# Attention with routed experts: a phase of the shared PSUM bank for the turned outputs, and the value sums moved by two units

**Trace summary.** The page is one execution under the profiler, slowest core; times in us unless marked ns, Lnnn a source line. Parts: engine busy times, 40 slices in busy tenths (PEclk is TensorE's granted clock), DMA queues, the critical chain, the costliest instruction groups (busy, mean ns, idle before and its releaser), DMA issues.

```text
span 797.0 us, 13641 instructions
## 1 busy us (share of the span) xinstructions
PE 566.7 (71%) x4004; PEld 436.1 (55%) x4004; DVE 534.4 (67%) x1424; ACT 420.2 (53%) x869; POOL 368.2 (46%) x416
## 2 busy tenths in 40 slices
PE   0344986995999999999981029898898989992000
PEld 0232654663666566566541029888888888881000
DVE  1722563676685858678578867777777777771897
ACT  5123663465575647467550018887777877881000
POOL 8410221066452534444446724766766676674000
PEclk9997695579575858579575559999999999997555
DMA  4999898799766554659112345888778787834885
GB/s 110 236 241 213 223 245 198 198 253 258 199 158 128 126 144 137 156 128 275 61 59 90 112 156 177 272 275 271 254 264 264 259 267 251 284 128 147 330 308 218
DMA packets 68881, 160.88 MB, mean 202 GB/s; under 512 B 12441, under 2 KB 32943, under 8 KB 66784
## 3 DMA queue, kind: packets, MB, share of 16 engines
q1 hardware_dynamic: 47024, 98.75, 43.4%
q0 software_dynamic: 19632, 59.43, 24.8%
q10 hardware_dynamic: 2176, 2.10, 0.8%
HBM read 90.34 MB, written 74.07 MB: 206 GB/s over the span
## 4 chain that ended last, share of the span: by engine, by line
PE 42%; DMA 26%; issue 8%; DVE 8%; SPq 8%; ACT 4%; POOL 3%; POOLq 0%; ACTq 0%; DVEq 0%
DMA X<-x_rows 13%; PE ST L1245 12%; PE OX L1262 10%; PE SC L1231 7%; DMA ACC<-y_rows 4%; DVE OT L1020 4%; SPq L428 4%; PE SC L1394 4%; DMA k_scr<-KS 3%; POOL x_rows L626 3%; DMA KP<-k_scr 2%; DMA y_rows<-PE_T,IDX 2%; PE ST L1380 2%; ACT PE_T L1176 2%; PE ST L1406 2%
## 5 line engine op out<-in xcount | busy, mean ns | idle before, releaser
L730 DVE TENSOR_REDUCE MX<-SC 128x4 f32<-128x1024 f32 x128 | 155.0, 1220 | 117.6 <-PE SC L1231 117.6
L1082 ACT ACTIVATE PE_T<-ST 128x512 f32<-128x512 f32 x256 | 139.2, 598 | 168.0 <-PE ST L1245 166.9
L670 POOL DMA_INDIRECT y_rows<-PE_T,IDXE x128 | 127.1, 993 | 88.1 <-ACT PE_T L1176 37.5
L626 POOL DMA_INDIRECT x_rows<-XN,IDX x128 | 125.0, 977 | 76.9 <-DVE IDX L787 41.5
L1245 PE MATMUL ST<-QC,KP 80*128 80x256 f32 x512 | 131.2, 387 | 10.3 <-ACT PE_T L1082 10.1
L1231 PE MATMUL SC<-KP,QC 32*128 32x256 f32 x512 | 82.9, 413 | 69.9 <-issue 27.3
L1394 PE MATMUL SC<-XTP,WP 128*128 128x320 f32 x768 | 124.7, 312 | 0.0
L1245 PEld LDWEIGHTS ST<-QC,KP 80*128 80x128 f32 x512 | 95.3, 254 | 40.3 <-issue 24.6
L1394 PEld LDWEIGHTS SC<-XTP,WP 128*128 128x128 f32 x768 | 114.7, 190 | 0.1
L1231 PEld LDWEIGHTS SC<-KP,QC 32*128 32x128 f32 x512 | 51.6, 248 | 113.7 <-issue 102.2
L1262 PE MATMUL OX<-PE_T,V 128*32 128x256 f32 x1024 | 97.6, 516 | 0.0
(11 more groups left out here) (134 smaller groups left out, 816.2 us busy)
## 6 DMA issues: line engine op xcount, KB each, us to landing
W<-experts_dram SPq DMA_DIRECT2D x64, 384.0 KB, 6.7
x_rows<-FILL POOLq DMA_DIRECT2D x40, 576.0 KB, 8.2
XE<-x_rows SPq DMA_DIRECT2D x64, 288.0 KB, 6.9
ACC<-y_rows SPq DMA_DIRECT2D x16, 1024.0 KB, 7.3
QC<-q_scr SPq DMA_DIRECT2D x64, 128.0 KB, 5.4
X<-x_rows SPq DMA_DIRECT2D x32, 144.0 KB
k_scr<-KS SPq DMA_DIRECT2D x16, 256.0 KB, 5.7
q_scr<-QS SPq DMA_DIRECT2D x16, 256.0 KB, 3.3
```

The costliest lines, as they stand in the source:

```text
L626: pool.indirect_dma_start(x_rows, bass.IndirectOffsetOnAxis(ap=IDX[:, rows, k:k + 1], axis=0), XN2[:, rows, :], None).then_inc(dispatched[ ...
L670: pool.indirect_dma_start(y_rows, bass.IndirectOffsetOnAxis(ap=IDXE[:, n % YS, j:j + 1], axis=0), Y[:, n % YS, j, :], None, bounds_check=T ...
L730: nc.vector.tensor_reduce(MX[:, u // 4].rearrange("p r (j g) -> p j r g", j=2)[:, :, :, group(u) % 4], SC[:, u % 2, :, :].rearrange("p j ( ...
L1082: nc.scalar.activation(PE_T[:, h % EXP_RING, :], ST[:, j, :], ACT.Exp, scale=SCALE).then_inc(exp_done, 1)
```

**Timings so far.**

- median of 3 runs: 800.73 us (790.25 to 800.95)
- the profiled execution: its time, its span: 798.8 us, 797.0 us
- TensorE matmul busy: 566.7 us, 71%
- VectorE busy: 534.4 us, 67%
- ScalarE busy: 420.2 us, 53%
- GpSimd busy: 368.2 us, 46%
- mean granted TensorE clock: 0.784

**Computes.**

```python
def xattn(q, k, v):                       # q = layernorm(x); k = v = ctx, (32, 64, 256)
    qh = q.reshape(b * 8, 8, 256); kh, vh likewise
    qk = einsum('bdm,bdn->bmn', qh, kh) / sqrt(8)
    return einsum('bmn,bcn->bcm', softmax(qk, axis=-1), vh).reshape(b, 64, 256)

x = x + tanh(g_xattn) * xattn(layernorm(x), ctx, ctx)
h = layernorm(x)
top_v, top_i = top_k(softmax(h @ router.T), 8)
x = x + tanh(g_ffn) * sum_e comb[:, e] * (silu(h @ gate_e.T) * (h @ up_e.T)) @ down_e.T
```

**Patch.** The four transposes of the finished sums go to MISC instead of OX, as a phase of their own between `ma` and `mb`, behind unit 3 instead of unit 2. `weigh` reads them from MISC. They wait for what reads `ma`'s outputs, and `mb`, which moves from unit 4 to unit 5, waits for `weigh`. OX is free for the next tile as soon as ScalarE has copied it, so the first three groups of sums move from units 4, 6 and 7 to 2, 4 and 6; the fourth stays at unit 0 of the next turn. On ScalarE the copies of `mb`'s outputs move from unit 5 to 6, and the copy of the normalised rows from unit 6 to 5.

```diff
@@ VectorE
             def weigh(T):
-                heads = OX[:, :].rearrange("p (g w) -> p g w", w=32)[:, :, 0:2 * VC].rearrange("p g (b c) -> p g b c", c=VC)
+                heads = MISC[:, :].rearrange("p (g w) -> p g w", w=32)[:, :, 0:2 * VC].rearrange("p g (b c) -> p g b c", c=VC)
                 need(dve, o_turned, T.count(-2, 1, 1))
@@ ScalarE
-                    if u == 5:
+                    if u == 5 and T.has(2):
+                        q_high(T, 2)
+                    if u == 6:
                         if T.has(0):
                             put_max(T, 0, 0)
                         if T.has(-3):
                             s = T.slot(-3)
                             need(act, misc_b, T.count(0, 1, 1))
                             nc.scalar.copy(XT2[:, s], MISC_XT).then_inc(xt_copied, 1)
-                    if u == 6 and T.has(2):
-                        q_high(T, 2)
@@ TensorE, sums
                 if k == 0:
                     need(pe, v_in[s], T.slot_count(d, 16))
-                    need(pe, weighed, T.count(d, 2, 0))
+                    need(pe, o_copied, T.count(d, 1, 0))
@@ TensorE, turn_sums
                 need(pe, o_copied, T.count(-2, 1, 1))
+                if T.has(-1):
+                    need(pe, max_put, T.count(-1, 2, 2))
+                if T.has(-4):
+                    need(pe, rexp, T.count(-4, 1, 1))
+                if T.has(-5):
+                    need(pe, place, T.count(-5, 4, 1))
                 for r in range(MT):
                     for p in range(2):
                         at = r * D + p * P
-                        mm = nc.tensor.transpose(OX[:, at:at + P], O2[:, p * D + r * P:p * D + (r + 1) * P], IDENT[:, :])
+                        mm = nc.tensor.transpose(MISC[:, at:at + P], O2[:, p * D + r * P:p * D + (r + 1) * P], IDENT[:, :])
                 mm.then_inc(o_turned, 1)
@@ TensorE, mb
+                if T.has(-2):
+                    need(pe, weighed, T.count(-2, 2, 2))
@@ TensorE, turn
-                    if u == 2 and T.has(-2):
+                    if u == 3 and T.has(-2):
                         turn_sums(T)
-                    if u == 4:
+                    if u == 5:
                         mb(T)
-                    if u in (4, 6, 7) and T.has(-1):
-                        sums(T, -1, (4, 6, 7).index(u))
+                    if u in (2, 4, 6) and T.has(-1):
+                        sums(T, -1, (2, 4, 6).index(u))
                     if u == 7 and T.has(-2):
                         mc(T)
```

**Predicted.** TensorE was taken to bound the attention loop except for one wait a turn. Six or seven fast turns at 0.8 us give 5 us, DVE perhaps about 1 us; 800.7 - 5.5 gives 795 us, range 784 to 806.

**Outcome.** The edit cost 5.9% of the run time.

| | before | after |
|---|---|---|
| median of 10 runs | 798.1 us (790.25 to 804.34) | 844.34 us (842.28 to 845.38) |
| ratio, 95% interval | | 1.0587 [1.055, 1.0624] |
| span of the profiled execution | 797.0 us | 841.1 us |

The change made the kernel 5.9% slower. It adds and removes no matmul, yet TensorE's busy time grew. The first two lines are the page's busy times, of before and then of after; the columns are busy us, share of the span, and instructions.

A forecast was written before the change was run, and what follows sets the result against it.

The forecast's parts named there:

- The step that failed: Attention loop, turns at the low clock: TensorE runs without a gap, so reordering matmuls gains nothing, 0 us.
- the wait that the prediction priced: Fast turns, after unit 3: TensorE idles 1.19 us for ScalarE's exponentials, about 7.5 us in the loop's second half.
- The clock: Attention loop: a denser TensorE may get the high clock for less time, eating the gain; no size or own chance given.
- the router's exponential: Behind unit 3, the moved transposes need ScalarE's router exponential finished, so 0.3 us of waiting returns.
- The predicted gain of 0.8 us a fast turn: Unit 2's end to unit 4's end at the high clock: 4.4 us instead of 5.2 us.
- The rival: Shared bank, four phases in series: 1 us lost in each of 16 turns, 815 us; slower by over 2% 0.06.

**Why the prediction was wrong.**

The prediction was 795 us with a range of 784 to 806; 844.34 us came, against 798.1 us before.

**The main cause: the change took the high clock from the attention loop.** TensorE ran there at 1.2 GHz throughout, where before it had 2.4 GHz for part of the time in nearly every second turn. Four matmuls of the transposed scores took 1.22 us in every turn, where the high level needs 0.74. The same 4004 matmuls took 635.4 us instead of 566.7, 68.7 us more. The span grew by 44.1 us; the other 24.6 us went into time in which TensorE had been idle before (from 60 to 440 us it was idle for 56.5 us before and for 6.9 after). The high clock came, before, in eight of nine rises when the transposes of the `mb` phase were followed directly by a group of sums; the change put `mb` at unit 5 and the sums at 2, 4 and 6, so that scores follow `mb`. With the sums at 2, 5 and 7, so that a group stands behind `mb` again, the changed kernel took 801.5 us. With only `mb` moved from unit 4 to 5 the kernel before took 834.3 us instead of 794.2. Ten redundant transposes added to `mb` brought the changed kernel to 788.6 us without moving anything; with the same number spread over four places it took 874.0 (a single run).

**The step that failed** was the first one. Of a turn at the low clock it said that "nothing can be gained there, since the change adds and removes no matmul: it only reorders them". The sum took the level of the clock in each turn as given and priced only the gaps. But here the order of the matmuls decided whether the level rose. A turn at the low level takes 25.9 us (`mb` starts at 250.88 and again at 276.75 us in the trace of after). Before, a full turn at the high level took 16.8 us, from one start of `ma` to the next:

```profile
359.24 0.38 PE L1277 MATMUL ST<-IDENT,MXR 128*80 128x128 f32 x2
...
376.03 0.38 PE L1277 MATMUL ST<-IDENT,MXR 128*80 128x128 f32 x2
```

Nine microseconds a turn hung on the clock, and 1.2 us on the wait that the prediction priced.

**The clock was named, with the wrong reason and size.** The prediction said that a denser TensorE might get the high level for less time, and that this would eat the gain. TensorE was denser (busy without a gap from 80 to 440 us), but that was a result of the low rate. Where ten redundant transposes were added in one place, the clock rose again and the time fell from 844.3 to 788.6 us. There, more transposes in a row did not cost the high clock but brought it.

**The wait.** The prediction wanted to remove 1.19 us in which TensorE waited behind unit 3 for ScalarE's exponentials, in six or seven fast turns. That wait did vanish: in the loop's second half it went from 7.7 us in total to none. This shows little, since in the turns at the low rate it did not arise before either. With the sums at units 2, 5 and 7, where the clock does rise, it is mostly replaced by one of up to 0.9 us on the router's exponential (5.0 us in seven waits), where the prediction had put 0.3 us, and that kernel is 1.1% slower than the one before, not faster. The predicted gain of 0.8 us a fast turn did not show in any measured time.

**The rival.** The prediction's strongest way to a slower kernel was 1 us lost in each turn at the four phases of the shared bank, 815 us. It was not the cause: in after TensorE does not wait at the bank in the loop, and with the bank phase kept and the sums at 2, 5 and 7, 801.5 us were measured.

**What the skill says of it.** The Trainium skill, "TensorE: Matmul & The Clock Gate", section "The HAM clock gate (the "warmup" mystery)", has as its rule that "the default state is throttled, and activity releases the throttle". The trace agrees with that sentence only if activity is not read as the profile's busy share: TensorE was busy for 360 us on end and stayed at 1.2 GHz. The Trainium skill, same page, section "HAM oscillation — how this bites in real kernels", names a wait for data as what costs the high clock; here none was needed. The caution of the Trainium skill, in the first of these sections, that the clock's trace events can be unreliable agrees with this case: a granted clock of 1.00 stands in the columns of after beside durations of the low level.

**What stays open:** which property of the transposes and sums lets them raise the clock where the score matmuls (L1231 and L1245), back to back, do not. Nor is it shown what ends a high stretch. Before, five of the nine ended right behind the wait of 1.2 us for the exponentials, four of these 14 us after the rise. That wait is not enough by itself: at 364.3 us TensorE resumed after it, and the sums that followed still took 1.07 us, the high level's time. With the sums at 2, 5 and 7, where this wait has gone and one of 0.7 us on the router's exponential stands some 2 us before the fall, six of seven high stretches lasted 13 to 14 us too. With ten transposes in one place the clock did not rise more often (eight times against nine) but was high for longer: the mean granted clock from 200 to 330 us was 0.81, against 0.66 before.

**What to carry to other kernels.**

Before moving matmuls within a TensorE-bound loop, find in the timeline what the engine did just before each rise of its clock, and price a move that takes that stretch apart by the difference between a turn at the low and one at the high level (25.9 against 16.8 us here), not only by the gaps that it closes. A schedule that spreads the transposes and sums can be the slower one, as here (844.3 against 798.1 us); one that crowds them can be the faster, even with redundant work (788.6 us). Take the clock from the durations of one form of matmul and not from the mean granted clock alone.

**What the runs showed of the hardware.**

- Ten redundant transposes a turn in one place brought 55.7 us (844.3 to 788.6 us); the same number spread over four places cost 29.6 us (844.3 to 874.0 us, a single run).
- Moving one group of four transposes by one unit (and the copies of its outputs with it), so that scores and not sums followed it, cost 40 us (794.2 to 834.3 us).
- A continuously busy TensorE stayed at 1.2 GHz for 360 us (four 80x256 matmuls 1.22 us, against 0.74 at the high level).
- The granted clock of a run can read higher when the engine was slower: 0.919 after against 0.784 before, and 0.92 for the kernel of 874 us. In both, no change of the level was on record for nearly the whole loop.
